# Second attention: mask products on three sets of 32 rows at the head of a tile, reciprocals scaled by VectorE

## The edit

The mask rows are held three times, in rows 0 to 31, 32 to 63 and 64 to 95 of `mask3`, the three parts in the first three rows of each set. The mask product of a group now contracts over one set of 32 rows, starts the bank's sum in place of ending it, and the three stand together at the head of the tile, from tile 1 on ahead of the wait for the transposed input. `rec3s`, the reciprocals times a constant, is made by VectorE right behind the reciprocals, in place of GpSimd, for the last tile too. `pick`, made once, says for every row which of the three parts it holds.

```diff
--- before.py
+++ after.py
@@ -62,6 +62,7 @@
     GATE, UP = (1, 2, 6), (3, 4, 5)
     SIL = 6
     BY_POOL, BY_VECTOR = (1, 2, 4, 5), (0, 3)
+    MR = 32
     WARM = 16
     LAST_BY_POOL, LAST_BY_VECTOR = (1, 2, 4), (0, 3, 5)
 
@@ -176,6 +177,7 @@
         unscale = col("unscale", 2)
         btmp = col("btmp", 2)
         mscale = col("mscale")
+        pick = col("pick", 3)
         nm3, nm4 = col("nm3"), col("nm4")
         rec3s = col("rec3s", H)
         nmx = col("nmx", 5)
@@ -334,7 +336,7 @@
         n3 = sems("ln3_stats", "ln3_moments", "ln3_var_eps", "ln3_shift", "xn3_ready", "x16_high", "x16_ready",
                   "xT3_ready_0", "xT3_ready_1", "scores3_done", "max3_ready", "max3_scaled", "scores3_shifted",
                   "exp3_heads", "exp3_done", "sum3_ready", "rec3_ready", "rec3_scaled", "probs3_ready", "P16_high",
-                  "P16_ready", "aT_high_0", "aT_high_1", "aT_low_0", "aT_low_1", "last_probs3", "last_rec3", "last_lows",
+                  "P16_ready", "aT_high_0", "aT_high_1", "aT_low_0", "aT_low_1", "last_probs3", "last_lows",
                   "last_high", "last_low", "pads3_zeroed",
                   "attn3_out", "x_after_attn3", "ln4_stats", "ln4_moments", "ln4_var_eps", "ln4_shift", "rstd34_ready",
                   "xn4_ready", "absmax_ready")
@@ -405,6 +407,7 @@
 
         SCALE_STEPS = 11
         ADDMASK_STEPS = 9
+        MASK_ROWS = len(HG) * MR
         full = NI - 1
         LAST_S, LAST_V = sum(on_scalar), len(units) - sum(on_scalar)
 
@@ -545,8 +548,8 @@
             s = n0["small_loaded"]
             load_small(clipx, clip_x.rearrange("(a n) -> a n", a=1).to_broadcast([P, 1]), s)
             load_small(clipd, clip_down.rearrange("(a n) -> a n", a=1).to_broadcast([P, 1]), s)
-            load_small(am3[0:3, :], add_mask.rearrange("b x y k -> (b x y k)").rearrange("(a n) -> a n", a=1)
-                       .to_broadcast([3, B * L]), s)
+            load_small(am3[0:MASK_ROWS, :], add_mask.rearrange("b x y k -> (b x y k)").rearrange("(a n) -> a n", a=1)
+                       .to_broadcast([MASK_ROWS, B * L]), s)
             load(Wv1s, Wv1.rearrange(two, p=P), n0["w_value1_loaded"])
             load(Wo1s, Wo1.rearrange("(q p) n -> p q n", p=P), n0["w_out1_loaded"])
             for b in range(1, B):
@@ -722,15 +725,11 @@
                     nc.gpsimd.tensor_tensor(P16[i % 2][:, 1, cols_], es[i % 2][:, cols_], P16[i % 2][:, 0, cols_],
                                             ALU.subtract).then_inc(n["P16_ready"], 1)
 
-                if i == NT - 1:
-                    pool.wait_ge(n["last_rec3"], 1)
-                    scale_probs(0)
-                elif is_tile(i):
-                    pool.wait_ge(n["rec3_ready"], i + 1)
-                    nc.gpsimd.tensor_scalar(rec3s, rec3, PROB_SCALE, None, ALU.mult).then_inc(n["rec3_scaled"], 1)
+                if is_tile(i):
                     pool.wait_ge(n["rec3_scaled"], i + 1)
                     scale_probs(0)
-                    scale_probs(1)
+                    if i < NT - 1:
+                        scale_probs(1)
                 ln = slice(0 if is_tile(s + 2) else 1, 2 if is_tile(j) else 1)
                 if ln.start < ln.stop:
                     if is_tile(s + 2):
@@ -1118,12 +1117,14 @@
 
                 a_ = n0["addmask_steps"]
                 wait(dve, a_, k)
-                am, pieces, parts = am3[0:3, :], [p_[0:3, :] for p_ in am3p], [b_[0:3, :] for b_ in am3b]
+                rows = slice(0, MASK_ROWS)
+                am, pieces, parts = am3[rows, :], [p_[rows, :] for p_ in am3p], [b_[rows, :] for b_ in am3b]
                 if k == 0:
                     dve.wait_ge(n0["constants_made"], 7)
                     dve.wait_ge(n0["pads_zeroed"], 1)
                     dve.wait_ge(n0["small_loaded"], 48)
-                    ins = v.tensor_scalar(am, am, LOWEST, mscale[0:3, :], ALU.max, ALU.mult)
+                    v.tensor_reduce(pick, ident[:, 0:MASK_ROWS].rearrange("p (g r) -> p r g", g=len(HG))[:, 0:3, :], AX.X, ALU.add)
+                    ins = v.tensor_scalar(am, am, LOWEST, mscale[rows, :], ALU.max, ALU.mult)
                 elif k == 1:
                     ins = v.tensor_copy(parts[0], am)
                 elif k == 2:
@@ -1135,11 +1136,11 @@
                 elif k == 5:
                     ins = v.tensor_copy(parts[2], pieces[1])
                 elif k == 6:
-                    ins = v.tensor_scalar(am3r[0:3, :], parts[0], ident[0:3, 0:1], None, ALU.mult)
+                    ins = v.tensor_scalar(am3r[rows, :], parts[0], pick[rows, 0:1], None, ALU.mult)
                 elif k == 7:
-                    ins = v.scalar_tensor_tensor(pieces[2], parts[1], ident[0:3, 1:2], am3r[0:3, :], ALU.mult, ALU.add)
+                    ins = v.scalar_tensor_tensor(pieces[2], parts[1], pick[rows, 1:2], am3r[rows, :], ALU.mult, ALU.add)
                 else:
-                    ins = v.scalar_tensor_tensor(mask3[0:3, :, :].rearrange("p b k -> p (b k)"), parts[2], ident[0:3, 2:3],
+                    ins = v.scalar_tensor_tensor(mask3[rows, :, :].rearrange("p b k -> p (b k)"), parts[2], pick[rows, 2:3],
                                                  pieces[2], ALU.mult, ALU.add)
                 ins.then_inc(a_, 1)
 
@@ -1346,8 +1347,10 @@
 
                     dve.wait_ge(n["sum3_ready"], 2 * s + 2)
                     dve.wait_ge(n["exp3_heads"], s + 1)
-                    wait(dve, n["rec3_scaled"], s)
                     v.reciprocal(rec3, sum3).then_inc(n["rec3_ready"], 1)
+                    dve.wait_ge(n["rec3_ready"], s + 1)
+                    wait(dve, n["probs3_ready"], 2 * s)
+                    v.tensor_scalar(rec3s, rec3, PROB_SCALE, None, ALU.mult).then_inc(n["rec3_scaled"], 1)
 
                 def last_part(part, low):
 
@@ -1365,10 +1368,7 @@
                             .then_inc(n["last_probs3"], 1)
 
                 if s == NT:
-                    dve.wait_ge(n["rec3_ready"], NT)
-                    dve.wait_ge(n["probs3_ready"], 2 * (NT - 1))
-                    v.tensor_scalar(rec3s, rec3, PROB_SCALE, None, ALU.mult).then_inc(n["last_rec3"], 1)
-                    dve.wait_ge(n["last_rec3"], 1)
+                    dve.wait_ge(n["rec3_scaled"], NT)
                     last_part(0, False)
                 if is_tile(s):
                     largest(0)
@@ -1715,32 +1715,45 @@
             def step3(s):
                 n, i = n3, s - 2
 
-                def scores(q):
-                    h0, nh = HG[q]
+                def score_bank(q):
+                    return banks[3 * (s % 2) + q][:, 0:HG[q][1] * L]
+
+                def mask(q):
+                    nh = HG[q][1]
                     if q == 0:
                         wait(pe, n["exp3_heads"], s - 1)
                     else:
                         wait(pe, n["scores3_shifted"], 2 * (s - 2) + q)
-                    o_ = banks[3 * (s % 2) + q][:, 0:nh * L]
+                    rows = slice(q * MR, (q + 1) * MR)
+                    mm(score_bank(q).rearrange("p (h k) -> p h k", h=nh), ones3[rows, :],
+                       mask3[rows, batch(s):batch(s) + 1, :].to_broadcast([MR, nh, L]), True, False)
+
+                def scores(q):
+                    h0, nh = HG[q]
                     for l, r in ((0, 0), (0, 1), (1, 0)):
                         for c in range(NC):
-                            mm(o_, xT3[s % 2][:, l * NC + c, :], G1[r][:, batch(s), c, h0 * L:(h0 + nh) * L],
-                               c == 0 and l + r == 0, False)
-                    mm(o_.rearrange("p (h k) -> p h k", h=nh), ones3[:, :],
-                       mask3[:, batch(s):batch(s) + 1, :].to_broadcast([P, nh, L]), False, True)\
-                        .then_inc(n["scores3_done"], 1)
-
-                if is_tile(s):
+                            last = mm(score_bank(q), xT3[s % 2][:, l * NC + c, :], G1[r][:, batch(s), c, h0 * L:(h0 + nh) * L],
+                                      False, l == 1 and c == NC - 1)
+                    last.then_inc(n["scores3_done"], 1)
+
+                if s == 0:
+                    pe.wait_ge(n1["relu_ready"], NT)
+                    mask(0)
+                    mask(1)
                     pe.wait_ge(*landed("xT3_ready", s))
-                    if s == 0:
-                        pe.wait_ge(n1["relu_ready"], NT)
+                    scores(0)
+                    scores(1)
+                    pe.wait_ge(n1["y2_ready"], NT)
+                    mask(2)
+                    scores(2)
+                elif is_tile(s):
                     if s == 1:
                         pe.wait_ge(n1["fold_low"], 2 * folds(U_LAST))
-                    scores(0)
-                    scores(1)
-                    if s == 0:
-                        pe.wait_ge(n1["y2_ready"], NT)
-                    scores(2)
+                    for q in range(len(HG)):
+                        mask(q)
+                    pe.wait_ge(*landed("xT3_ready", s))
```

(2 more changed lines are left out.)

## The computation

```python
def _L1_xattn_ref(query, key, value, mask, Wq, Wk, Wv, Wo):
    q = _split_heads(query @ Wq)
    k = _split_heads(key @ Wk)
    v = _split_heads(value @ Wv)
    scores = jnp.einsum('bhqd,bhkd->bhqk', q, k) / jnp.sqrt(D_KV)
    scores = scores + mask                      # mask: (B, 1, 1, 77)
    attn = jax.nn.softmax(scores, axis=-1)
    ctx = jnp.einsum('bhqk,bhkd->bhqd', attn, v)
    ctx = ctx.transpose(0, 2, 1, 3).reshape(query.shape[0], -1, N_HEADS * D_KV)
    return ctx @ Wo

x = x + _L0_xattn_ref(_layernorm(x), ctx_1024, mask_BxS2_bk0, ...)
x = x + _L0_ffn_ref(_layernorm(x), ...)
x = x + _L1_xattn_ref(_layernorm(x), ctx_1024, ctx_1024, mask_Bx1x1xS2_ff0, ...)
x = x + _L1_ffn_ref(_layernorm(x), ...)
```

## Where the time went without the edit

| | |
|---|---|
| time, median of 3 runs | 567.94 us (565.42 to 569.7) |
| the profiled execution: its time, its span | 566.16 us, 564.4 us |
| mean granted TensorE clock | 0.972 |
| busy share of the span: PE, DVE, ACT, POOL | 90%, 84%, 68%, 65% |
| second attention (TensorE's mask products) | 221.5 to 451.5 us |

### Its profile

How to read it: one execution, slowest core, us unless ns; L and a number is a source line. 1 busy time by engine, 2 the same in 40 slices (tenths; PEclk the granted TensorE clock), 3 DMA queues, 4 the chain that set the end, 5 groups by cost and what they waited for, 6 DMA issues and landing times.

```text
span 564.4 us, 11175 instructions
## 1 busy us (share of the span) xinstructions
PE 505.5 (90%) x3192; PEld 355.3 (63%) x3192; DVE 476.5 (84%) x1350; ACT 381.7 (68%) x1027; POOL 366.9 (65%) x490
## 2 busy tenths in 40 slices
PE   8869999999999998798898999999999975989395
PEld 6547776778787865465566767676766762434283
DVE  2778899898998986899898989898998866899786
ACT  2334555455555555979898988898888843999591
POOL 1014666554554544787888998899988951999330
PEclk9988999999999999899999999999999987999789
DMA  7940101021031027574788576566656650442298
GB/s 248 376 138 2 33 6 39 1 39 38 1 76 22 18 50 197 105 113 88 144 163 167 115 113 113 108 117 108 111 97 104 127 103 19 94 95 56 77 356 285
DMA packets 153157, 60.14 MB, mean 107 GB/s; under 512 B 136008, under 2 KB 148873, under 8 KB 153097
## 3 DMA queue, kind: packets, MB, share of 16 engines
q1 hardware_dynamic: 149189, 50.34, 42.1%
q0 software_dynamic: 3600, 8.91, 4.7%
q10 hardware_dynamic: 308, 0.18, 0.2%
HBM read 12.88 MB, written 4.19 MB: 30 GB/s over the span
## 4 chain that ended last, share of the span: by engine, by line
DVE 17%; PE 16%; ACT 8%; DMA 8%; POOL 6%; issue 4%; DVEq 0%; POOLq 0%; ACTq 0%
PE bank L1565 15%; DMA work<-work 8%; POOL work L722 3%; DVE small L1481 3%; ACT work L1034 3%; DVE small L1324 3%; DVE arena L1476 2%; ACT work L930 1%; DVE work L1303 1%; DVE work L1334 1%; DVE small L1157 1%; POOL small L742 1%; ACT work L939 1%; DVE small L1342 1%; DVE work L1457 1%
## 5 line engine op out<-in xcount | busy, mean ns | idle before, releaser
L1565 PE MATMUL bank<-arena,work 128*128 128x256 f16 (+2 forms) x1536 | 226.4, 300 | 17.2 <-DMA work<-work 17.1
L1565 PEld LDWEIGHTS bank<-arena,work 128*128 128x128 f16 x1536 | 149.8, 99 | 79.6 <-DMA work<-work 16.0
L1565 PE MATMUL bank<-work 128*128 128x128 f32 (+3 forms) x704 | 126.2, 327 | 2.8 <-POOL work L681 2.0
L1565 PEld LDWEIGHTS bank<-work 128*128 128x128 f32 (+1 forms) x704 | 100.5, 194 | 11.5 <-POOL work L681 3.4
L722 POOL TENSOR_TENSOR work<-work 128x770 f16<-128x770 f32 (+1 forms) x62 | 82.9, 1359 | 0.4 <-ACT work L950 0.4
L713 POOL TENSOR_TENSOR work<-work,small 128x770 f32<-128x770 f32 (+1 forms) x63 | 78.9, 1272 | 2.7
L930 ACT ACTIVATE work<-bank,small 128x77 f32<-128x77 f32 x160 | 64.3, 414 | 1.1
L1324 DVE TENSOR_REDUCE small<-bank 128x5 f32<-128x385 f32 (+1 forms) x96 | 54.8, 571 | 10.2 <-PE bank L1565 9.9
L689 POOL TENSOR_TENSOR small<-small 128x2 f32<-128x2 f32 (+1 forms) x34 | 33.7, 991 | 41.7 <-DVE small L1261 41.6
L1157 DVE BATCH_NORM_STATS2 small<-x_sb 128x6 f32<-128x256 f32 x128 | 48.2, 414 | 1.4 <-DVE x_sb L1223 0.6
L705 POOL TENSOR_TENSOR x_sb<-x_sb,sdrow 128x256 f32<-128x256 f32 x32 | 23.3, 729 | 39.5 <-DVE sdrow L1218 39.5
(11 more groups left out here) (177 smaller groups left out, 959.8 us busy)
## 6 DMA issues: line engine op xcount, KB each, us to landing
work<-work POOLq DMA_DIRECT2D x15, 384.0 KB, 3.7
out_x<-x_sb SPq DMA_DIRECT2D x7, 512.0 KB, 3.7
x_sb<-in_x SPq DMA_DIRECT2D x3, 1024.0 KB, 13.1
work<-work POOLq DMA_DIRECT2D x7, 256.0 KB, 2.3
work<-work SPq DMA_TRANSPOSE x105, 3.4
xn<-xn POOLq DMA_DIRECT2D x3, 384.0 KB, 2.8
arena<-in_L_xattn_Wk SPq DMA_DIRECT2D x1, 1024.0 KB, 10.7
arena<-in_L_xattn_Wq SPq DMA_DIRECT2D x1, 1024.0 KB, 11.0
```

The lines of the kernel that those rows point to most:

```text
L1565: return nc.tensor.matmul(o_, l, r, start=start, stop=stop)
```

## Expected

In the second attention TensorE (7.16 us a tile) and a chain through the other engines (7.37 us) were taken to bind almost equally. Half of 10.6 us was counted: 567.9 - 5.4 = 562.5 us, range 555.5 to 569 us.

## On the chip

The edit cost 3.5% of the run time.

The changed kernel takes 587.09 us (median of 4 runs, 585.93 to 588.84) against 566.68 us for the kernel before (4 runs): a ratio of 1.0347, 95% interval 1.0305 to 1.0388, or 20.4 us slower. The forecast was 562.5 us.

A forecast was written before the change was run, and what follows sets the result against it.

The forecast's parts named there:

- Most of the addition fits in VectorE's idle time: Second attention: VectorE gains GpSimd's 0.29 us operation, but idles 0.44 us a tile before its first maximum, waiting for TensorE.
- GpSimd's handover a little earlier: Second attention, long chain: GpSimd loses 0.29 us a tile plus its handover, right before the scaling of the probabilities.
- Three mask products take 0.2 us in place of 0.54, and 0.33 us a tile comes off: TensorE, second attention: mask products on different rows and banks run at the same time, if the array allows it.
- the term of 10.6 us over 32 tiles: TensorE's gapless tiles: 0.33 us a tile from overlapping mask products, 10.6 us at the most; half was counted.
- The long chain: Waits through the other engines in the second attention: 7.37 us a tile, 4.76 us of it a transpose TensorE waits for.
- The slower side: Masks do not overlap, two (0.36 us) precede the scores, VectorE adds 0.3 us: 578 us; slower by over 1% 0.09.

## Looking back

### Why the prediction was wrong

**Main cause.** The change made the kernel 20.4 us slower, from 566.68 to 587.09 us, mainly because GpSimd, freed of its 0.29 us operation (the reciprocals times a constant), starts its scaling of the probabilities ahead of VectorE's low part of x (the subtraction of 256 columns that leaves the fp16 remainder of x), and VectorE's operation then waits for GpSimd's to end. That subtraction, which the change does not touch, went from a median of 416 ns to 1452 ns, and its 32 instances from 19.6 to 44.7 us. VectorE's waits for TensorE ahead of its maxima fell from 9.9 to 0.6 us over the kernel, so what grows there beyond its idle time shows in the time of the kernel. With one wait added that lets the low part go first, all work kept, the kernel took 575.92 us. With the operation that VectorE gained made twice, it took 587.72 us, hardly more than the 587.09 us of the changed kernel. With the operation moved but every mask product as before, it took 588.44 us; with only the masks changed, 566.54 us against 566.75. With no operation at all between reciprocals and scaling, on either engine, it still took 582.02 us, 14.6 us more than before, and 566.53 us when the low part went first there too: giving VectorE work is not what hurts most, taking it from GpSimd is.

**"Most of the addition fits in VectorE's idle time": the step that failed.** The forecast counted durations and found 0.44 us of idle time a tile on VectorE for an operation of 0.3 us. It left the durations of all other operations as they were. The idle time was used up, VectorE waited for nothing more, and its tile went to 7.70 us, because one operation grew by 1.04 us. The 0.44 us was also a mean over 23 tiles of waits that came 14 times and were up to 1.9 us long (waits of the kernel before: total us, times, longest us):

```profile
DVE small L1324 <- PE bank L1565: 9.9, 14, 1.9
```

The trace of the kernel before had it on show: the low part took 0.42 us in most tiles and 1.62 us where it started 0.14 us behind GpSimd's scaling. A mean of 613 ns over a median of 416 ns says that something happens in some tiles; the forecast took its chain of waits from a stretch in which it stands with 1.15 us, and did not ask why:

```profile
356.82 1.15 DVE work L1303
```

**"GpSimd's handover a little earlier" was counted as a gain, and was the harm.** That GpSimd hands over sooner looked like time saved. But its own 0.29 us operation had held its large one back, and on top of it GpSimd was often still at work when the reciprocals came. Changed, it waits for VectorE's reciprocals (10.0 us of such idle time in the trace, against 3.4 us before), so it starts right behind them, at 353.07, while VectorE has a reduction of 0.56 us to do before the low part at 353.37. From 314 us on, the order repeats itself in every tile. That it keeps itself up, a slow VectorE leaving GpSimd to wait for it, fits these waits but was not tested.

**"Three mask products take 0.2 us in place of 0.54, and 0.33 us a tile comes off": the overlap was right, the gain was not.** The products do overlap: they held TensorE for 0.31 us together. The Trainium skill, in "TensorE: Matmul & The Clock Gate", section "Part 3: Packing small matmuls — row/col tiling", says that products on different parts of the array, in units of 32 rows and 32 columns, run at the same time; the trace agrees. But a tile of TensorE without a gap went from 6.96 to 6.83 us only, 0.13 us. The 7.16 us that the forecast took for such a tile held a gap of 0.2 us behind the third mask product. And the last of the products with 256 columns now holds TensorE for 0.20 us ahead of the masks, in place of 0.11 us. So the term of 10.6 us over 32 tiles was 4 us at the most; half of it was counted as gain (5.4 us in the sum, where half of 10.6 is 5.3), and the masks alone gave a ratio of 0.9997 (0.9972 to 1.0022). TensorE's share of the chain of waits fell from 34.1% to 6.3%, and GpSimd's came in its place: a tile of GpSimd without a gap took 6.90 us before (from 406.57 to 413.47) and 6.83 us with the masks changed, and TensorE's waits for a transpose stayed. The long chain that the forecast set beside it was read loosely too: its transpose of 4.76 us stands once in the 14.74 us of two tiles, not once in 7.37 us. That GpSimd is the bound with the masks alone is read from the chain; no run tested it by making GpSimd's work shorter without the collision.

**The slower side was named with a wrong mechanism.** The forecast did name a way to a slower kernel, and priced it at 578 us: masks that do not overlap, and VectorE's own 0.3 us for the added operation. The masks do overlap. The added operation is worth 5.1 us where the collision is there (587.09 less 582.02), and 9.4 us where the low part goes first (575.92 less 566.53), since it then runs into GpSimd itself: 767 ns in the median in place of 175.

**How the two costs add up.** From 587.09 us, the order of the two engines put right takes off 11.2 us, the added operation left out takes off 5.1 us, both take off 20.6 us and lead to 566.53 us, a ratio of 0.9981 (0.9957 to 1.0006) to the kernel before. So nothing of the loss is left over, though that kernel also does without the 0.29 us operation that the kernel before had on GpSimd. Not tried: a GpSimd operation of 0.29 us put back as mere delay, with VectorE still scaling.

### What to carry to other kernels

An operation whose mean lies well above its median is slow in some tiles only, and a collision with another engine can be the reason, as here; look at what runs beside it in the slow ones before moving anything on either engine. Between VectorE and GpSimd the order of start matters more than the sum of work: a 0.29 us operation on GpSimd was what kept a 1.5 us one from standing in VectorE's way, and a wait that puts the short VectorE operation first took 11 us off a kernel. Where two engines need almost the same time a tile (here 6.96 and 6.90 us), little can be expected of a gain on one of them alone. And a tile said to run without a gap has to be held against its neighbours: one tile of 7.16 us stood beside many of 6.96 us, and the difference was larger than the gain itself.

### What the runs showed of the hardware

VectorE's low part of x, an operation with two inputs in SBUF, did not slow down in proportion beside GpSimd; its end followed that of GpSimd's operation by 0.3 us. The subtraction of 256 columns took 407 to 424 ns in the run where a wait put it first, and 1.45 us when it started 0.30 us into a GpSimd operation of 1.48 us. GpSimd's operation waits in its turn: started 0.12 us behind the low part, it took 1.64 us in place of 1.48 us, and over the kernel before 1.50 to 1.70 us wherever it started 0.05 to 0.25 us behind. The three low parts of the changed kernel that took 2.76 to 2.91 us, until both of GpSimd's scalings were over, show that an earlier start by 0.07 to 0.22 us does not always win. The Trainium skill, in "SBUF — State Buffer", section "Who interferes with whom", says, DVE being VectorE: "A DVE instruction with two SBUF inputs contends with a GpSimd instruction that reads SBUF". The trace agrees, with the 416 ns against 1452 ns above.

It hit a small operation with one tensor input as well: a multiplication of 16 columns, 175 ns alone, took 767 ns in the median when it was issued during GpSimd's low parts, and ended within 0.03 us of them. The same section says that `tensor_scalar` can enter a mode with two ports, and can then contend with GpSimd; these runs agree as to the wait, and do not show the mode. Two multiplications of a single column kept their 0.15 us during GpSimd's scaling (at 355.20 and 355.31 us in the same run). VectorE's reductions, the reciprocal and the operations with an input in PSUM kept their times beside the same GpSimd operations: with the low part first, the reduction of five heads took 0.55 us at 355.39 and at 362.63 us, both during GpSimd's scaling, and the reciprocals 0.25 us at 352.05 us, during its low parts.

Three mask products of 32 rows, on different rows and into different banks, held TensorE for 0.31 us in place of 0.18, 0.18 and 0.21 us for the same three over 128 rows. The product ahead of them took 0.20 us in place of 0.11 us, and the tile as a whole gained 0.13 us.
